# Router scores as weighed sums on VectorE, and a second output stage whose inverse sums are spread by DMA

## The diff under test

In output 0 the score products, their row copies and the small transposes go. VectorE multiplies each normalised tile with the router's weights, broadcast over partitions, and sums along the row. The tile's transposes stand two products behind instead of one, with a ring of four tiles. The next stage turns the 128x16 scores into rows and stores them. In attention 1 the first block of output 1 (multiplied and split) is made in the last pair of heads. In output 1 the inverse sums come spread over the partitions by four broadcast transfers for each block instead of by matmuls; there are six banks in turn, four row buffers, and one buffer for each block's values.

```diff
 # output 0
-    RING = 3
+    RING = 4
-            sp.dma_start(wr[:, :], I["w_router"]).then_inc(wr_in, 16)
+            sp.dma_start(wr[:, :], I["w_router"].partition_broadcast(P)).then_inc(wr_in, 16)
 # TensorE
-            def scores(b):
...
-                mm3(pe, score_banks(b)[0][0:2, :], [((wrh[:, c, :], wrl[:, c, :]), (G.xTh[:, c, cols], G.xTl[:, c, cols]))
-                                                    for c in range(NC)]).then_inc(sc_mm, 1)
-            def pairs(b):
...
                     output(t)
-                    if t >= 1:
-                        transposes(t - 1)
-                    if b >= 1 and k == 1:
-                        scores(b - 1)
-                    if b >= 1 and k == 2:
-                        pairs(b - 1)
+                    if t >= 2:
+                        transposes(t - 2)
+            transposes(NT - 2)
             queries(0)
             transposes(NT - 1)
             queries(1)
-            scores(NB - 1)
-            pairs(NB - 1)
 # VectorE
+            def score(t):
+                if t == 0:
+                    dve.wait_ge(wr_in, 16)
+                dve.wait_ge(xn_ready, t + 1)
+                wait(dve, sc_done, t)
+                dve.scalar_tensor_tensor(weighed[:, :], xn[:, t % RING, :], 1.0, wr[:, :], ALU.mult, ALU.mult,
+                                         accum_out=G.score[:, t:t + 1]).then_inc(sc_done, 1)
...
                 total(t)
                 variance(t)
-                if t >= 1:
-                    low(t - 1)
+                if t >= 2:
+                    low(t - 2)
                 scales(t)
+                if t >= 1:
+                    score(t - 1)
 # qkv, at its head
+            pe.transpose(G.ps[7][0:NT, 0:P], G.score[:, :], G.ident[:, :]).then_inc(score_mm, 1)
...
+            act.wait_ge(score_mm, 1)
+            act.activation(scores, G.ps[7][0:NT, 0:P], ACT.Copy).then_inc(score_sb, 1)
 # attention 1 and output 1
+def spread_inverses(queue, S, b, z, sem):
+    for j in range(P // HD):
+        queue.dma_start(z[j * HD:(j + 1) * HD, :, :],
+                        S.rden[b].rearrange("(g j) t -> j g t", j=P // HD)[j].partition_broadcast(HD)).then_inc(sem, 16)
 # attention 1, last pair
-                        for n in range(2):
-                            sp.dma_start(z[:, n, :], S.rden[n, :, :]).then_inc(z_in, 16)
+                        spread_inverses(sp, S, 0, G.out_z, z_in)
...
+                        if last and u == 2 * NB - 1 and j == len(plans[u % NB].keys) - 2:
+                            for g in range(NC):
+                                act.wait_ge(on, g + 1)
+                                act.activation(G.out_oh[:, g, :], G.out_o[:, g, :], ACT.Copy).then_inc(ohi, 1)
...
                         onehots()
+                        dve.wait_ge(z_in, 64)
+                        dve.wait_ge(out_o_in, 16)
+                        for g in range(NC):
+                            dve.tensor_tensor(G.out_o[:, g, :], G.out_z[:, g, :], G.out_o[:, g, :], ALU.mult).then_inc(on, 1)
                         chosen()
+                        for g in range(NC):
+                            dve.wait_ge(ohi, g + 1)
+                            dve.tensor_tensor(G.out_ol[:, g, :], G.out_o[:, g, :], raw(G.out_oh[:, g, :]), ALU.subtract)
 # output 1: SyncE
             sp.dma_start(dn[:, :], sums_of(S.den, 2, NB)).then_inc(den_in, 16)
+            inverses(1)
             values(1)
             sp.wait_ge(rden, 1)
             sp.dma_start(sums_of(S.rden, 2, NB), dn[:, :]).then_inc(rden_out, 16)
+            values(2)
...
             sp.wait_ge(rden_out, 16)
+            inverses(2)
             values(3)
+            inverses(3)
 # output 1: VectorE
-            split(0)
             dve.wait_ge(den_in, 16)
             dve.reciprocal(dn[:, :], dn[:, :]).then_inc(rden, 1)
-            for b in range(NB):
-                if b + 1 < NB:
-                    split(b + 1)
-                if b + 2 < NB:
-                    inverses(b + 2)
+            for t in range(NT):
+                b, k = t // BT, t % BT
+                if b + 1 < NB:
+                    normal(b + 1, k)
...
+                dve.wait_ge(o_mm, t + 1)
+                dve.wait_ge(r_in[t % R.ROWS], 16 * (t // R.ROWS + 1))
+                dve.tensor_tensor(r[:, t % R.ROWS, :], G.ps[t % BANKS], r[:, t % R.ROWS, :], ALU.add).then_inc(res, 1)
+                if b + 1 < NB:
+                    low(b + 1, k)
 # output 1: TensorE
-            spread(0)
             for t in range(NT):
-                wait(pe, res, t - 1)
+                wait(pe, res, t - BANKS + 1)
...
-                if k == 0 and b + 1 < NB:
-                    spread(b + 1)
-            R.transposed(pe, G, 0)
+                if t == NT - 2:
+                    R.transposed(pe, G, 0)
```

More of the change, by code:

```diff
@@ L1008, in stage_output0 @@
         G.sem("b_" + n) for n in ("var", "sd", "rstd", "xn", "xt", "hi", "lo", "res", "link"))
-    wr_in, wrh_done, wr_done, sc_mm, row_sb, pair_mm, pair_sb, r_stored = (G.sem("b_" + n) for n in (
-        "wr_in", "wrh", "wr", "sc_mm", "row_sb", "pair_mm", "pair_sb", "r_stored"))
-    RING = 3
+    wr_in, sc_done, r_stored = (G.sem("b_" + n) for n in ("wr_in", "sc", "r_stored"))
+    RING = 4
     xn_stored = [G.sem(f"b_xn_stored{n}") for n in range(RING)]
-    row_stored = [G.sem(f"b_row_stored{n}") for n in range(2)]
     with ExitStack() as stack:
@@ L1031, in stage_output0 @@
         rstd, shift = M.sb("rstd", [P, 2]), M.sb("shift", [P, 2])
-        xn, row = M.sb("xn", [P, RING, D]), M.sb("row", [2, 2, TB])
-        wr, wrh, wrl = M.sb("wr", [P, NC]), M.sb("wrh", [P, NC, 2], F32R), M.sb("wrl", [P, NC, 2], F32R)
+        xn, wr, weighed = M.sb("xn", [P, RING, D]), M.sb("wr", [P, D]), M.sb("weighed", [P, D], BF16)
         block = stack.enter_context(nc.Block())
@@ L1079, in store @@
                 sp.dma_start(S.r[t * P:(t + 1) * P, :], G.X[:, t, :]).then_inc(r_stored, 16)
-            def store_scores(b):
-                sp.wait_ge(row_sb, b + 1)
-                sp.dma_start(S.score[b * TB:(b + 1) * TB].unsqueeze(0), row[0:1, b % 2, :]).then_inc(row_stored[b % 2], 16)
             def key_weights(c):
@@ L1255, in normal @@
                 wait(act, res_ready, t - RING + 1)
+                wait(act, sc_done, t - RING + 1)
                 if t >= RING:
@@ L1265, in high @@
                                ACT.Copy).then_inc(hi_ready, 1)
[L1267 to L1271, removed]
             rectified(0)
@@ L1283, in _ @@
                 b, k = t // BT, t % BT
-                if t >= 1:
-                    high(t - 1)
+                if t >= 2:
+                    high(t - 2)
                 normal(t)
-                if b >= 1 and k == 1:
-                    score_row(b - 1)
                 for n in halves_at(b, k):
@@ L1362, in _ @@
             lows(2)
[L1364 to L1371, removed]
+            dve.memset(G.score[:, :], 0.0)
             for t in range(NT):
                 b, k = t // BT, t % BT
-                if b >= 1 and k == 3:
-                    score_columns(b - 1)
                 total(t)
                 variance(t)
+                if t >= 2:
+                    low(t - 2)
+                scales(t)
                 if t >= 1:
-                    low(t - 1)
-                scales(t)
+                    score(t - 1)
                 for n in halves_at(b, k):
@@ L1388, in _ @@
                     attended(b + 1, (2 * k - 2, 2 * k - 1))
+            low(NT - 2)
             low(NT - 1)
-            score_columns(NB - 1)
-            dve.wait_ge(pair_sb, NB)
+            score(NT - 1)
+            dve.wait_ge(sc_done, NT)
 def stage_qkv(nc, G, I, S):
@@ L1399, in stage_qkv @@
         G.sem("qkv_" + n) for n in names)
-    tab_in, first_in = G.sem("qkv_tab_in"), G.sem("qkv_first_in")
+    tab_in, first_in, score_mm, score_sb, score_out = (
+        G.sem("qkv_" + n) for n in ("tab_in", "first_in", "score_mm", "score_sb", "score_out"))
     qk_out, v_out = ([G.lasting_sem(f"qkv_{n}{k}") for k in range(2)] for n in ("qk_out", "v_out"))
@@ L1415, in stage_qkv @@
         vs = M.sb("vs", [P, 2, H0, 2 * HD])
+        scores = G.kvb[0:NT, 0, :]
         gam = t2[:, 0, 0:4 * HD]
@@ L1456, in _ @@
                     store_heads(sp, t, k)
+                if t == BT:
+                    sp.wait_ge(score_sb, 1)
+                    sp.dma_start(S.score.rearrange("(t p) -> t p", p=P), scores).then_inc(score_out, 16)
                 if t in (0, 1):
@@ L1463, in _ @@
             sp.wait_ge(first_in, 96 * (NB - 1))
+            sp.wait_ge(score_out, 16)
         @block.tensor
@@ L1478, in transposes @@
                     wait(pe, hl_done, 2 * (t - 1) + k + 1)
+                    if t == 0 and k == 1:
+                        pe.wait_ge(score_sb, 1)
                     for g in range(NC):
@@ L1722, in stage_attend1 @@
```

(153 more changed lines are left out.)

37 lines of the change are left out of this document (6 added, 31 removed).

## What the kernel has to compute

```python
x = x + L0_attn(xn) + L0_ffn(xn)           # first output stage
xn = layernorm(x)
# router of layer 1, one score for each token
scores = einsum('btd,d->bt', xn, w_router)
_, idx = top_k(scores, T // 8)             # 256 tokens for the routed block
# attention of layer 1: 16 heads of width 32, then
attn = softmax(q @ k.T / sqrt(32)) @ v     # kernel: unnormalised o and row sums, divided later
x = x + attn_heads_joined @ w_out + L1_ffn(xn)   # second output stage, then the routed block
```

## Where the time went without the edit

| | before |
| --- | --- |
| median of 3 runs | 1667.73 us (1664.67 to 1669.33) |
| profiled execution | 1670.91 us, span 1669.2 us |
| TensorE busy | 1549.7 us (93%) |
| VectorE busy | 993.7 us (60%) |
| output 0, 536 to 664 us: TensorE / VectorE busy, granted clock | 119.00 / 65.03 us, 0.99 |
| output 1, 1369.7 to 1446.6 us: TensorE / VectorE busy, granted clock, traffic | 62.09 / 38.28 us, 0.89, 170 GB/s |
| TensorE idle in output 1, waiting for VectorE to empty a bank into a row buffer (L2403) | 12.0 us in 4 waits, longest 4.4 |

### One profiled run, no edit

How to read it: one execution, slowest core, us unless ns; L and a number is a source line. 1 busy time by engine, 2 the same in 40 slices (tenths; PEclk the granted TensorE clock), 3 DMA queues, 4 the chain that set the end, 5 groups by cost and what they waited for, 6 DMA issues and landing times. The chain is left out here.

```text
span 1669.2 us, 23334 instructions
## 1 busy us (share of the span) xinstructions
PE 1549.7 (93%) x7008; PEld 1073.0 (64%) x7008; DVE 993.7 (60%) x2739; ACT 720.6 (43%) x1218; POOL 463.8 (28%) x686
## 2 busy tenths in 40 slices
PE   5999999999999998999789999999999987899898
PEld 4877888887667776788545555555554545547484
DVE  5453666666566545877566776656677754575121
ACT  5533656565674333233234455555555541116010
POOL 0000777776432322322201121122121141130000
PEclk9999999999999999899869999999999988999899
DMA  4002222221002224467790413422431115604200
GB/s 171 1 1 82 86 88 95 78 97 58 26 26 83 95 84 127 122 187 201 218 328 19 111 35 84 112 62 56 111 66 53 62 59 166 210 29 202 101 1 13
DMA packets 100811, 158.76 MB, mean 95 GB/s; under 512 B 12004, under 2 KB 63332, under 8 KB 93160
## 3 DMA queue, kind: packets, MB, share of 16 engines
q1 hardware_dynamic: 95432, 147.34, 28.8%
q0 software_dynamic: 1920, 5.51, 1.2%
q10 hardware_dynamic: 3360, 4.72, 0.8%
HBM read 114.67 MB, written 42.87 MB: 94 GB/s over the span
## 5 line engine op out<-in xcount | busy, mean ns | idle before, releaser
L2064 ACT ACTIVATE l_pt<-banks 128x1024 f32<-128x1024 f32 (+3 forms) x288 | 218.5, 811 | 165.8 <-PE banks L1942 163.7
L2134 DVE CUSTOM_DVE_ANT_0 stage<-banks,l_edges 128x384 f32<-128x384 f32 (+3 forms) x384 | 201.7, 542 | 102.6 <-issue 101.6
L1979 PE MATMUL banks<-l_pt,l_v 128*64 128x512 f32 (+3 forms) x1152 | 230.6, 522 | 2.4 <-POOL l_pt L2036 2.4
L699 POOL TENSOR_TENSOR ex_hl<-ex_h,ex_hh 128x512 fp32r<-128x512 f32 x128 | 165.4, 1298 | 81.4 <-ACT ex_hh L667 81.2
L2035 POOL TENSOR_TENSOR l_turn<-l_before 128x2 f32<-128x2 f32 x192 | 39.8, 207 | 422.7 <-ACT l_pt L2064 413.1
L2137 DVE TENSOR_REDUCE l_mx<-banks 128x1 f32<-128x384 f32 (+1 forms) x208 | 113.2, 544 | 50.3 <-PE banks L1920 49.5
L732 DVE SCALAR_TENSOR_TENSOR ex_rw<-banks,ex_wb 128x512 f32<-128x512 f32 x128 | 88.3, 690 | 79.2 <-PE banks L75 79.1
L1979 PEld LDWEIGHTS banks<-l_pt,l_v 128*64 128x64 f32 x1152 | 70.3, 140 | 95.3 <-issue 71.7
L667 ACT ACTIVATE ex_hh<-ex_h 128x512 fp32r<-128x512 f32 x128 | 80.9, 632 | 103.7 <-DVE ex_h L740 102.0
L1920 PE MATMUL banks<-k,q 96*128 96x384 f32 (+3 forms) x296 | 95.1, 414 | 18.7 <-PEq L2777 8.4
L73 PE MATMUL banks<-ex_xlh,ex_wh 128*128 128x512 f32 x256 | 101.7, 397 | 2.1 <-DVE ex_rw L732 2.1
(11 more groups left out here) (405 smaller groups left out, 3384.8 us busy)
## 6 DMA issues: line engine op xcount, KB each, us to landing
ex_wb<-gates_by_expert SPq DMA_DIRECT2D x16, 1024.0 KB, 4.7
layer_v<-qkv_vs SPq DMA_DIRECT2D x16, 512.0 KB, 4.9
l_v<-layer_v SPq DMA_DIRECT2D x8, 1024.0 KB, 16.6
layer_qk<-qkv_yh SPq DMA_DIRECT2D x31, 256.0 KB, 3.2
layer_qk<-qkv_yl SPq DMA_DIRECT2D x31, 256.0 KB, 3.6
ex_ws<-ew_in SPq DMA_DIRECT2D x16, 384.0 KB, 5.0
l_q<-layer_qk SPq DMA_DIRECT2D x12, 512.0 KB, 8.0
l_k<-layer_qk SPq DMA_DIRECT2D x12, 512.0 KB, 13.7
```

What stands on the lines that cost most here:

```text
L699: pool.tensor_tensor(hl[:, k % RING, :], h[:, k % RING, :], raw(hh[:, k % RING, :]), ALU.subtract).then_inc(hl_done, 1)
L1979: last = pe.matmul(bank[h * 2 * HD:(h + 1) * 2 * HD, (qa - b * BT) * P:(qz + 1 - b * BT) * P], v[par][:, kt, h, :], pt[:, step_part(b, j), ...
L2064: act.activation(pt[:, step_part(b, j), :, 0:width], G.banks[:, 2 * slot:2 * slot + 2, 0:width], ACT.Exp, scale=scale).then_inc(p_done, 1)
L2134: dve.tensor_tensor_reduce(cutoff[:, n % 4, 0:width], G.ps[5 + n % MB][:, 0:width], masked, 1.0, NEG, ALU.add, ALU.max, mx[:, h, m, c:c + ...
```

## Forecast, written ahead of the run

TensorE was taken to set the time where the change acts. Savings of 15 us in the first output stage and 21 us in the second, called 35 together, less 1 to 2 us for attention's end, gave 1634 us, range 1623 to 1648.

## On the chip

Faster: a run takes 1.6% less time than it did.

The changed kernel takes 1640.46 us (median of 4 runs, 1635.97 to 1641.65), the one before 1667.22 us on the same chip: ratio 0.9843, 95% interval 0.9822 to 0.9863. It is 26.8 us faster; 33 us had been forecast.

A forecast was written before the change was run, and what follows sets the result against it.

The forecast's parts named there:

- First output stage, 15 us net: Output 0: removing score products, small transposes, waits and tail, less a cost in the next stage, saves 15 us net.
- 3 us of tail: End of output 0: after the last score row's copy, a transpose, copy and store go; 3 us more taken back.
- 1 us back: Head of the stage after output 0: a transpose and a copy added there cost 1 us.
- VectorE's 16 new passes: Output 0: 16 added passes over 128x512, perhaps 0.7 to 0.9 us each, on a VectorE busy only half the stretch.
- The end of the attention stage, 1 to 2 us longer: End of attention 1: 1 to 2 us kept back from the gain for a longer end of the stage.
- Second output stage, 52 us of TensorE and 21 us saved: Output 1, 73 us before: 45 us of product matmuls plus 7 us of idle and low clock, saving 21 us.
- 10 us for the second block's arrival, 8 us to split it, 5 us idle ahead of it: Output 1: second block's inverses and values, with rows and gathers, need about 10 us, VectorE's split 8; TensorE idles 5.
- With six banks and four rows the waits end.: Output 1: six banks and four row buffers end the waits, including 12 us for the two output rows.
- 2 us of low clock: Output 1 after the change: 2 us allowed for low clock, beside 5 us idle ahead of the second block.
- lower clock after each wait: Output 1 before the change: matmuls at a lower clock after each wait, counted in the rest beyond 45 us of products.
- on quiet queues: Output 1: a 1 MB block lands in 5.5 us on quiet queues; cited when judging 3 MB of new spread traffic.
- The strongest way to a slower kernel: Spread transfers land after over 15 us, every block and the last pair's end wait: 1675 us; slower given 0.02.

## Looking back

### Why the prediction was right in its direction and 6 us short of its time

The main cause of the gain is work taken off TensorE, which sets the time in both stages, and it shows in two lengths. The first output stage fell from 148.8 to 134.8 us while TensorE's busy time in it fell by 13.7 us; the second, up to the routed block's first product, from 76.9 to 65.7 us while TensorE's busy time fell by 8.9 us (62.1 to 53.2) and its idle time by 2.3. With the scores alone moved the kernel was 0.9938 times the one before (0.9915 to 0.9962), with the second stage alone rebuilt 0.9941 (0.9918 to 0.9964); each shortened its own stage.

- *First output stage, 15 us net.* The forecast took 11 us of score products, 2 us of transposes and waits, 3 us of tail, and 1 us back. It came to 14.0 us there and 1.3 us in the next stage. The sum held; its small terms did not all, and that they cancel is luck. The matmuls and transposes gave 13.7 us, but TensorE's idle time in the stage, which the tail was to shorten, fell by 0.3 us only: waits of 3.9 us went, and a wait for the split of the last block's attention values grew from 1.8 to 4.8 us. The microsecond that the next stage should have cost did not show; the 1.3 us that it gained are within its scatter. VectorE's 16 new passes were put at 0.7 to 0.9 us each and off the path: 0.75 us each, and no wait is put down to them. What the transposes' place two products behind gives by itself was not run.
- *The end of the attention stage, 1 to 2 us longer.* No sign of it: the stage ends 2.07 us after its last value store is issued, before and after, and the split of the first block is done (at 1347.33 us) ahead of that store (1348.04). But the stage's length scatters by 5 us between executions, so such a cost could not have been seen.
- *Second output stage, 52 us of TensorE and 21 us saved.* This step failed, by its sizes. From TensorE's first matmul to the end of its last product, which is what the forecast counted, the stage came to 63.9 us (73.4 before); 9.5 us were saved there, and 1.8 us behind it, where the routed block's first transposes now stand ahead of the last products. Of the 11.9 us too much, 5.7 are idle time (10.7 us against 5) and 6.2 are matmul time (53.1 us, eight small transposes included, against 45 and 2 for a low clock).
- *10 us for the second block's arrival, 8 us to split it, 5 us idle ahead of it.* The arrival took 16.25 us (issued at 1350.52, multiplied at 1366.77). That the idle around its split was still only 7.1 us (6.09 and three times 0.34) is luck: the splitting time of 8 us held, but TensorE could start after the first quarter of it, 2.1 us on, and not after the whole.
- *"With six banks and four rows the waits end."* TensorE's own waits for a bank did end (12.0 us before, none after). But VectorE waited 10.6 us for row buffers (24.1 before) whose store and next load take 3.7 and 4.6 us in the crowd, and through the late split TensorE 3.6 us more for the third block, which the forecast had put at nothing.
- *2 us of low clock.* The granted clock of the stage is 0.87. It was 0.50, the lower of its two levels (1.2 GHz), in the stage's first 3.3 us and again from 1369 to 1377 us, behind the wait of 6.09 us; behind that of 2.23 us it was 0.68 up to 1396 us, and behind those of 0.33 and 1.03 us it stayed at 1.00. The forecast's "lower clock after each wait" was too broad for the kernel before as well: behind one of its four waits for a bank, of 2.91 us, the matmuls ran at full pace.

The forecast's two stages, 15 and 21 us, also make 36 us and not 35.

What stands behind these sizes was run. Without the spread transfers, and no instruction of the computing engines taken out, the second stage took 51.2 us and TensorE waited 0.8 us for splits; on the forecast's count that is 49.4 us, 48.6 of them busy. So nearly all of the idle time and 4.6 us of the matmul time come from the spread traffic; another 3.6 us over the 45 counted, small transposes included, do not. With the same 3 MB loaded plainly over 128 partitions the stage took 57.6 us; with the same 3 MB in transfers of 32 partitions, 66.3 us, as with the spread ones (65.7).

The forecast counted the bytes and priced them by a plain block's landing in 5.5 us "on quiet queues"; in the 5.5 us of each of the two such loads of the kernel before the DMA engines were 81 and 98% busy, at 280 and 326 GB/s. The larger part, 8 us, was that a transfer to 32 partitions moves fewer bytes in a microsecond (266 GB/s in the stage's first 15 us, 331 with the plain loads) and holds up what is queued with it: a plain block of values behind the spread transfers landed in 14.3 us (median of three). The Trainium skill's page "SBUF — State Buffer" says under "Door 1: The DMA port swizzle" that partitions 0 to 31 reach 8 of the 16 ports by which transfers enter, and gives 27.2 GB/s for a port, an estimate of 218 GB/s for such a transfer. In the mean the trace agrees: while the first block's four spread transfers ran nearly alone, at the end of attention 1, the core moved 223 GB/s with its DMA engines 98% busy (253 in the first two microseconds, 193 in the last two):

```profile
1336.00:1340.00 4.00, 4.00 (x36) 2.08 (x34) 3.21 (x12) 1.65 (x3) 2.09 (x6) 1.00 0.98 223
```

The strongest way to a slower kernel had been named as spread transfers that take over 15 us to land, so that every block and the end of the last pair wait for them. In the second stage they landed in 4.3 to 13.2 us, half of them within 7.4, and in the last pair VectorE did not stand still ahead of its multiply. What came late was the plain block of values behind them, by which TensorE stood 6.09 us ahead of the second block. The spread traffic cost 11 to 14.5 us in all, less than the change took off TensorE (13.7 and 8.9 us), and so could not turn the sign.

### What to carry to other kernels

Work taken off the engine that sets the time came back here nearly microsecond for microsecond (13.7 us of matmuls, 14.0 us of stage; 8.9 and 11.2 in the other), although some waits went and others came in their place. When a transfer takes over an engine's work in a stage that already moves much, price it in the stage's full traffic, bytes and shape: here three megabytes cost 6.4 us plainly and 14.5 us in quarters of 32 partitions. Pulling the second block forward helped nothing here, because the engine that uses it adds other inputs in program order, and these then came late (1642.66 us, 0.9864 times the kernel before). Where an engine can start on the first quarter of a buffer, count that quarter and not the whole.

### What the runs showed of the hardware

- Four transfers of 32 partitions each were much slower than one of 128: some 260 against some 400 GB/s for the whole core in the first 8 us or so, with distinct or repeated source rows alike. Four of 128 partitions and the same 256 KB, issued in the same way, landed in 3.6 us, those of 32 partitions in 5.1. The Trainium skill's page "DMA: Bandwidth & Descriptors" has the rule for the highest bandwidth under "Rules for kernel authors" as 128 partitions and at least 1 MiB in one transfer; the two runs of 3 MB agree with it.
- A small store waited behind what its queue already held. The 64 KB of inverse sums, issued at 1353.05 in the trace after behind 2 MB on the same queue, landed 13.9 us later, and the third block's spread could only be issued at 1366.97; ahead of such a queue the row sums landed in 1.8 us. With the same 2 MB ahead of it on the queue, but the row loads, the gathers and the third block's values held back, the store landed in 7.8 us, so the other traffic counts as well.
